# Layer-3 attention with its context products one batch later, and the routing's zero tails from two queues after the counts

### What is the reference?

```
# layer 2, feed-forward: each token goes to its 2 best of 16 banks
logits = tensor @ Wr + br;  probs = softmax(logits)
topv, topi = top_k(probs, 2)          # gate = topv at topi
h = relu(tensor @ W1[e] + b1[e]);  y = h @ W2[e] + b2[e]
out = sum over e of gate[e] * y[e]

# layer 3, attention: 16 heads of 8, 256 tokens in a sequence
g = sigmoid(x @ Wg + bg)
penalties = res(g_i, g_j) * clip((s - 2) ** (1 - g) + 2 - |i - j|, 1e-32, 1)
scores = q @ k.T / sqrt(8) + log(max(penalties, 1e-32))
ctx = softmax(scores) @ v
# every layer
x = x + attention(xn) * silu(ffn(xn))
```

### What was edited?

In the routing, the 16 zero tails no longer wait for the scatters: a function `zero_tails` waits for the counts only and is called by SyncE for the even banks and by ScalarE for the odd ones. In the attention of layer 3, `values(j)` moves from batch 2j + 2 to batch 2j + 3 (the last stays behind the last batch), PT has 16 slots instead of 12, and the copy of the context and the waits follow. The first table preload of ACT is taken out, ACT's exponential for the output gate moves ahead of the second query copy, DVE's multiply and add for the output move from behind batch 0 to ahead of the first maximum, and on POOL the copy of X moves ahead of the batches and the gate product from batch 6 to batch 5.

```diff
--- before.py
+++ after.py
@@ -228,8 +228,8 @@
     return n // (2 * NB), n // 2 % NB, n % 2
 
 
-def att_buffers(nc, ctx, tag, **more):
-    return buffers(nc, ctx, tag, QP=[NA, T], KP=[NA, 2, T], QM=[2, SEQ], PT=[PSLOTS, 2, SEQ], OS=[NA, T], LG=[T], RG=[NA, T],
+def att_buffers(nc, ctx, tag, slots=PSLOTS, **more):
+    return buffers(nc, ctx, tag, QP=[NA, T], KP=[NA, 2, T], QM=[2, SEQ], PT=[slots, 2, SEQ], OS=[NA, T], LG=[T], RG=[NA, T],
                    DT=[T], Z=[NA, T], **more)
 
 
@@ -246,6 +246,8 @@
 
 def att_tensor(nc, pe, s, c, w, b, PB, w_out, masked, beside=None, ahead=None):
     VT, MXP = c.VT, c.MXP
+    late = int(masked)
+    slots = (3 + late) * NR
 
     def scores(n):
         a, sq, i = batch(n)
@@ -264,8 +266,8 @@
 
     def turn_max(n):
         pe.wait_ge(s.max_taken, 2 * n + 2)
-        if n >= 3:
-            pe.wait_ge(s.ctx_copied, (n - 1) // 2)
+        if n >= 3 + late:
+            pe.wait_ge(s.ctx_copied, (n - 1 - late) // 2)
         for qt in range(2):
             last = nc.tensor.transpose(PB[:, 7, SEQ + qt * 128:SEQ + qt * 128 + 128], MXP[:, n % 2, qt, :], c.ident)
         last.then_inc(s.turned, 1)
@@ -301,7 +303,7 @@
             for kt in range(2):
                 for r in range(NR):
                     last = nc.tensor.matmul(PB[32 * r:32 * r + 32, 7, 0:SEQ], VT[:, 2 * sq + kt, 8 * a + 2 * r + i, :],
-                                            b.PT[:, (NR * (2 * j + i) + r) % PSLOTS, kt, :], start=i == 0 and kt == 0,
+                                            b.PT[:, (NR * (2 * j + i) + r) % slots, kt, :], start=i == 0 and kt == 0,
                                             stop=i == 1 and kt == 1, tile_position=(0, 32 * r))
         last.then_inc(s.ctx_ready, 1)
 
@@ -325,8 +327,8 @@
             if ahead:
                 ahead(1)
         scores_turned(n, 0)
-        if n and n % 2 == 0:
-            values(n // 2 - 1)
+        if n > 1 + late and n % 2 == late:
+            values((n - late) // 2 - 1)
         scores_turned(n, 1)
     if ahead:
         ahead(2)
@@ -380,12 +382,14 @@
 
 
 def att_scalar(nc, act, s, c, b, PB, link, beside=None, ahead=None):
+    late = int(ahead is not None)
+    slots = (3 + late) * NR
 
     def exps(u):
         act.wait_ge(s.st_ready, u + 1)
-        if u >= PSLOTS:
-            act.wait_ge(s.ctx_ready, (u - PSLOTS) // (2 * NR) + 1)
-        nc.scalar.activation(b.PT[:, u % PSLOTS].rearrange("p k q -> p (k q)"), PB[:, 4 + u % STBANKS, :],
+        if u >= slots:
+            act.wait_ge(s.ctx_ready, (u - slots) // (2 * NR) + 1)
+        nc.scalar.activation(b.PT[:, u % slots].rearrange("p k q -> p (k q)"), PB[:, 4 + u % STBANKS, :],
                              ACT.Exp).then_inc(s.exp_done, 1)
 
     def copy_context(j):
@@ -402,8 +406,8 @@
     for n in range(BATCHES):
         exps(NR * n)
         exps(NR * n + 1)
-        if n and n % 2 == 0:
-            copy_context(n // 2 - 1)
+        if n > 1 + late and n % 2 == late:
+            copy_context((n - late) // 2 - 1)
         exps(NR * n + 2)
         exps(NR * n + 3)
         if ahead:
@@ -445,7 +449,7 @@
         for q in range(pool_tiles(n), NR):
             u = NR * n + q
             dve.wait_ge(s.exp_done, u + 1)
-            pt = b.PT[:, u % PSLOTS]
+            pt = b.PT[:, u % (4 * NR)]
             nc.vector.tensor_tensor(pt, pt, pen[:, 2 * batch(n)[1]:2 * batch(n)[1] + 2, :], ALU.mult).then_inc(s.weighed_dve, 1)
 
     take_max(0)
@@ -788,6 +792,13 @@
         def of(i):
             return c._replace(X=b.X[:, i % 2, :], S=b.SI[:, i % 2, :], XN=b.XN[:, i % 2, :])
 
+        def zero_tails(eng, banks):
+            eng.wait_ge(s.zero_set, 1)
+            eng.wait_ge(s.tails_ready, 1)
+            for e in banks:
+                row = eng.value_load(tails[0:1, e:e + 1], min_val=0, max_val=E2 * REGION - 128)
+                eng.dma_start(xs_mid[bass.ds(row, 128), :], b.ZR[:]).then_inc(s.padded, 16)
+
         with nc.Block() as block:
             @block.sync
             def _(sp):
@@ -809,14 +820,9 @@
                     if i + 2 < CHUNKS:
                         sp.wait_ge(saved[i % 2], 32 * (i // 2 + 1))
                         load(i + 2)
+                zero_tails(sp, range(0, E2, 2))
                 sp.wait_ge(s.saved0, 16 * CHUNKS)
                 sp.wait_ge(s.saved1, 16 * CHUNKS)
-                sp.wait_ge(s.tails_ready, 1)
-                sp.wait_ge(s.scattered0, 16 * TT * CHUNKS)
-                sp.wait_ge(s.scattered1, 16 * TT * CHUNKS)
-                for e in range(E2):
-                    row = sp.value_load(tails[0:1, e:e + 1], min_val=0, max_val=E2 * REGION - 128)
-                    sp.dma_start(xs_mid[bass.ds(row, 128), :], b.ZR[:]).then_inc(s.padded, 16)
                 sp.wait_ge(s.padded, 16 * (E2 + 1))
 
             @block.tensor
@@ -879,6 +885,7 @@
                     if i < CHUNKS:
                         gate_exp(nc, act, s, c, i)
                         ln_scalar(nc, act, s, c, PB[:, 1:5], link, i)
+                zero_tails(act, range(1, E2, 2))
 
             @block.vector
             def _(dve):
@@ -1696,7 +1703,7 @@
 def layer3_attention(nc, c, w, r, it, h, PB, out=None):
     with ExitStack() as ctx:
         s = semaphores(nc, ctx, AHEAD_SEMS + ATT_SEMS + LINKS + OUT_SEMS)
-        b = att_buffers(nc, ctx, "l3" if out is None else "l3n")
+        b = att_buffers(nc, ctx, "l3" if out is None else "l3n", slots=4 * NR)
         o = out_buffers(c, h)
 
         with nc.Block() as block:
@@ -1732,17 +1739,16 @@
             @block.scalar
             def _(act):
                 link = Link(act, s.act_link)
-                act.preload_act_table_set(EXP_LN)
                 if out is not None:
                     output_log(nc, c, o, link).then_inc(s.go_logged, 1)
-                for a in range(NA):
-                    copy_query(nc, act, s, b, PB, a, c.bqs)
+                copy_query(nc, act, s, b, PB, 0, c.bqs)
+                if out is not None:
+                    act.wait_ge(s.go_arg, 1)
+                    nc.scalar.activation(o.G, o.G, ACT.Exp).then_inc(s.go_sigmoid, 1)
+                copy_query(nc, act, s, b, PB, 1, c.bqs)
                 copy_keys_scalar(nc, act, s, c, b, PB, w.ka)
                 act.wait_ge(s.yT_ready, 1)
                 nc.scalar.activation(c.Y[:], PB[:, 7, :], ACT.Copy).then_inc(s.y_copied, 1)
-                if out is not None:
-                    act.wait_ge(s.go_arg, 1)
-                    nc.scalar.activation(o.G, o.G, ACT.Exp).then_inc(s.go_sigmoid, 1)
 
                 def ahead(n):
                     if n == 0:
@@ -1777,14 +1783,14 @@
                     output_argument(nc, o).then_inc(s.go_arg, 1)
                 copy_keys_vector(nc, dve, s, c, b, PB, w.ka)
                 copy_values(nc, dve, s, c, w, PB, True)
+                if out is not None:
+                    dve.wait_ge(s.lo_ready, 1)
+                    dve.wait_ge(s.go_sigmoid, 1)
+                    link(nc.vector.tensor_tensor(o.L, o.L, o.G, ALU.mult))
+                    nc.vector.tensor_tensor(o.L, c.X[:], o.L, ALU.add).then_inc(s.xo_ready, 1)
 
                 def ahead(n):
-                    if n == 0 and out is not None:
-                        dve.wait_ge(s.lo_ready, 1)
-                        dve.wait_ge(s.go_sigmoid, 1)
-                        link(nc.vector.tensor_tensor(o.L, o.L, o.G, ALU.mult))
-                        nc.vector.tensor_tensor(o.L, c.X[:], o.L, ALU.add).then_inc(s.xo_ready, 1)
-                    elif n == 3:
+                    if n == 3:
                         dve.wait_ge(s.gate_log, 1)
                         nc.vector.scalar_tensor_tensor(out=c.gb[:], in0=c.Y[:], scalar=0.0, in1=c.ga[:], op0=ALU.min,
                                                        op1=ALU.subtract).then_inc(s.gate_arg, 1)
@@ -1806,21 +1812,22 @@
                 nc.gpsimd.tensor_copy(c.XN[:], h.XN[:]).then_inc(s.kept, 1)
                 pool.wait_ge(s.y_copied, 1)
                 nc.gpsimd.tensor_tensor(c.lnc[:], c.SI0[:], c.Y[:], ALU.mult).then_inc(s.product, 1)
+                if out is not None:
+                    pool.wait_ge(s.xo_ready, 1)
+                nc.gpsimd.tensor_copy(c.X[:], h.X[:]).then_inc(s.kept, 1)
                 for n in range(BATCHES):
                     sq = batch(n)[1]
-                    if n == NEXT_TOKENS:
-                        if out is not None:
-                            pool.wait_ge(s.xo_ready, 1)
-                        nc.gpsimd.tensor_copy(c.X[:], h.X[:]).then_inc(s.kept, 1)
+                    if n == NEXT_TOKENS - 1:
                         pool.wait_ge(s.product, 1)
                         pool.wait_ge(s.gate_sigmoid, 1)
                         link(nc.gpsimd.tensor_tensor(c.lnc[:], c.lnc[:], c.gb[:], ALU.mult))
+                    if n == NEXT_TOKENS:
                         pool.wait_ge(s.kept, 2)
                         nc.gpsimd.tensor_tensor(h.X[:], c.X1[:], c.lnc[:], ALU.add).then_inc(s.x_ready, 1)
```

(2 more changed lines are left out.)

### What does the profiler show before the change?

One profiled execution on the slowest core, in us unless ns is written; L12 is line 12 of the kernel. 1 busy time (PEld: TensorE's weight loads), 2 busy tenths in 40 slices (PEclk: granted clock), 3 DMA queues, 4 the chain that ended last, 5 costly groups with the idle time before them and its releaser, 6 DMA issues. The chain is left out here.

```text
span 3879.5 us, 54950 instructions
## 1 busy us (share of the span) xinstructions
PE 2980.5 (77%) x20444; PEld 1615.0 (42%) x20444; DVE 2281.2 (59%) x3194; ACT 1785.7 (46%) x3998; POOL 1167.8 (30%) x854
## 2 busy tenths in 40 slices
PE   6888888878533588888873888888878887887887
PEld 3444444444222144444441444444444444444443
DVE  3445444444256377787784665665656666665655
ACT  2333333343132355555552554645455464645555
POOL 0000000000224145455453534433442433443331
PEclk9888988998755699999986998979889898989889
DMA  2000000000032023333331000000000000001000
GB/s 104 8 8 5 3 8 8 5 8 3 35 102 70 31 78 87 88 88 85 83 99 38 7 7 9 7 4 12 1 15 1 9 7 9 6 1 15 1 4 4
DMA packets 82463, 112.59 MB, mean 29 GB/s; under 512 B 9952, under 2 KB 47328, under 8 KB 81632
## 3 DMA queue, kind: packets, MB, share of 16 engines
q1 hardware_dynamic: 76896, 98.83, 8.4%
q0 software_dynamic: 5376, 11.02, 1.2%
HBM read 82.55 MB, written 27.26 MB: 28 GB/s over the span
## 5 line engine op out<-in xcount | busy, mean ns | idle before, releaser
L1435 POOL TENSOR_TENSOR l_ST<-l_ST,l_CT 128x1024 f32<-128x1024 f32 x128 | 316.6, 2474 | 354.3 <-DVE l_ST L1374 354.3
L1374 DVE TENSOR_TENSOR_SCAN l_ST<-l_DA,l_DB 128x1024 f32<-128x1024 f32 x128 | 356.3, 2784 | 4.4
L430 DVE TENSOR_REDUCE keep_MXP<-PB 128x4 f32<-128x1024 f32 x256 | 301.1, 1218 | 73.6 <-PE PB L261 73.6
L725 POOL MEMSET l_KV<- 128x4 f32 x8 | 0.8, 106 | 890.0 <-POOLq L109 890.0
L1824 POOL TENSOR_TENSOR l3n_PT<-l3n_PT,ahead_PEN 128x512 f32<-128x512 f32 x154 | 201.8, 1334 | 146.2 <-ACT l3n_PT L388 146.2
L388 ACT ACTIVATE l_PT<-PB 128x512 f32<-128x512 f32 x288 | 156.4, 594 | 181.2 <-PE PB L288 181.2
L1368 DVE TENSOR_TENSOR l_DB<-PB,l_BT 128x1024 f32<-128x1024 f32 x128 | 155.2, 1213 | 137.2 <-PE PB L1134 137.2
L1297 ACT ACTIVATE l_DA<-PB,keep_aneg 128x510 f32<-128x510 f32 x256 | 161.2, 684 | 160.5 <-DVE l_ST L1374 85.0
L1134 PE MATMUL PB<-l_DL,consts 32*128 32x512 f32 x512 | 166.0, 686 | 54.2 <-ACT l_DA L1297 39.4
L388 ACT ACTIVATE l3n_PT<-PB 128x512 f32<-128x512 f32 x224 | 121.6, 594 | 181.1 <-PE PB L288 181.1
L2019 ACT ACTIVATE l3f_PP<-PB,l3f_MN 128x128 f32<-128x128 f32 x448 | 158.7, 374 | 80.2 <-DVE l3f_MN L2085 80.2
(11 more groups left out here) (539 smaller groups left out, 7055.2 us busy)
## 6 DMA issues: line engine op xcount, KB each, us to landing
l_WB<-in_w2f_dram SPq DMA_DIRECT2D x80, 320.0 KB, 3.0
l_WB<-in_w2f_dram SPq DMA_DIRECT2D x80, 258.0 KB, 2.7
l_XR<-xs_mid SPq DMA_DIRECT2D x80, 64.0 KB, 1.8
ys_mid<-l_YO SPq DMA_DIRECT2D x80, 64.0 KB, 2.8
s_mid<-keep_S SPq DMA_DIRECT2D x18, 256.0 KB, 2.1
w3fs<-in_w3f_dram SPq DMA_DIRECT2D x1, 3127.0 KB, 18.3
x_mid<-keep_X SPq DMA_DIRECT2D x10, 256.0 KB, 3.2
keep_XI<-in_x_dram SPq DMA_DIRECT2D x9, 256.0 KB, 3.2
```

The costliest lines, as they stand in the source:

```text
L430: nc.vector.tensor_reduce(dst[:, 2 * pair:2 * pair + 2, :, 16 + n % 2], PB[:, 2 * pair:2 * pair + 2, :].rearrange("p r (t k) -> p r t k", ...
L1374: nc.vector.tensor_tensor_scan(b.ST[:, g % RING].rearrange("p k t -> p (k t)"), b.DA[:, g % 2].rearrange("p k t -> p (k t)"), b.DB[:, g % ...
L1435: nc.gpsimd.tensor_tensor(b.ST[:, g % RING], b.ST[:, g % RING], b.CT[:, k % 2, :].unsqueeze(1).broadcast_to([128, 2, T]), ALU.mult).then_i ...
```

### How fast was the old version?

| what | value |
|---|---|
| time, median of 3 runs | 3876.86 us (3842.46 to 3881.36) |
| the profiled execution, its own time | 3881.32 us |
| span in the profile | 3879.5 us |
| PE busy | 2980.5 us (77%) |
| DVE busy | 2281.2 us (59%) |
| ACT busy | 1785.7 us (46%) |
| POOL busy | 1167.8 us (30%) |
| mean granted TensorE clock | 0.874 of full speed |

### What happened to the run time?

Faster: a run takes 2.4% less time than it did.

The changed kernel takes 3755.72 us (median of 10 runs, 3743.37 to 3801.01) where the kernel before takes 3842.48 us (10 runs, 3833.86 to 3881.36). The ratio is 0.9762, with a 95% interval of 0.9716 to 0.9809: 2.4% faster; by the medians it is 87 us, or 2.3%. The forecast was 3844 us, from a median that the ten runs have since put 34 us lower.

What follows compares the result with a forecast made beforehand. It took SyncE's late tails to bound the routing's end, and PE and DVE waiting for each other the layer-3 attention. 17.5 us once plus 2 us in 8 attentions (16) made about 33: 3877 becomes 3844 us, range 3808 to 3864.

Steps and rivals of the forecast that it cites:

- the output's work: Layer-3 attention: DVE's multiply and add ahead of the first maximum cost about 1.1 us instead of 1.73, saving 0.6 us.
- The routing: End of the routing block: zero tails without the wait, split over two queues, start the next block 17.5 us earlier, once.
- Value products a batch later: Layer-3 attention: batch 6 some 3.4 us shorter, batch 7 about 2.4 us longer, taken as 1 us gained an attention.
- The table load: Layer-3 attention, ACT's path to the first scores: the 1.28 us load, if not put back, saves perhaps 0.5 us.
- The end of the attention: Layer-3 attention, batch 7: the value products moved there make it longer by about 2.4 us.
- the way to slower: Values delay batch 7's last exponentials 3.4 us, DVE adds 1.4 us: some 38 us lost, 3897 us; slower by over 1%: 0.05.

### Why was the prediction wrong?

**The main cause.** The kernel became 2.4% faster (87 us) chiefly because TensorE now keeps its full clock through most of the layer-3 attentions, and it does so because the output's work was moved away from batch 0, behind which the multiply and the add on DVE held PE up in batch 1. In the trace of before, the three batches with value products run at a granted clock of 0.55 to 0.62 and take 8.2 to 9.0 us; in that of after they run at 1.00 and take 5.2 us in five of the seven attentions of the loop. With that work alone moved, on DVE, ACT and POOL, the kernel took 3787 us, 62 us under the median of before, a ratio of 0.9801 (0.9745 to 0.9858), and the seven attentions of the loop 482.5 us for 539.9. Put back in the changed kernel, it cost 46.5 us in those attentions (510.9 for 464.4), and the kernel took 3815 us. The parts of this work on the three engines were not moved one by one; that it is DVE's part rests on the trace of before, where PE waits for DVE in batch 1 and the clock has fallen by batch 2, while POOL's moved part stood in batch 6. That the clock carries most of this, and not the hold alone, is shown by two runs that move nothing. Idle matmuls in PE's waits of batches 0 and 1 of the kernel before brought the seven attentions to 495.0 us, though PE did more and DVE was as late; six idle matmuls taken out ahead of batch 0 of the changed kernel cost it 64.3 us in them (528.7 for 464.4), and its one run took 3837.58 us.

**The step that failed.** The prediction took the length of each batch from the trace of before as fixed, and so priced the output's move by PE's wait alone, at 0.6 us an attention. With only this move the seven attentions got 8.2 us shorter each: batch 1, which had the wait, got 2.3 us shorter, and most of the rest comes from batches behind it that then run at the full clock. The forecast gain was 33 us, the measured one 87. The time of 3755.72 us lies 52 us under the range of 3808 to 3864 us; that the median it started from was 34 us too high explains only a part of this.

**The routing: direction right, the size a little off.** The prediction had the zero tails, no longer waiting and split over two queues, end before the last scatter, and put the next block 17.5 us earlier. The tails did end earlier, but the block became 13.8 us shorter. The missing 4 us are at GpSimd's end of the block, which no row of the page shows, but which the trace's own records of the sequencers have. Before (start, us, engine, instruction, line):

```
1255.47 5.28 GpSimd DRAIN L791
1272.68 0.33 Sync DMA_DIRECT2D L819 xs_mid<-l2r_ZR
1274.43 0.01 Sync DRAIN L791
```

After:

```
1216.64 0.97 GpSimd DMA_INDIRECT L1000 xs_mid<-l2r_XR,places
1219.13 5.28 GpSimd DRAIN L802
1224.57 0.02 Sync EVENT_SEMAPHORE L802
```

GpSimd drains for 5.28 us once its last scatter has landed. Before, that lay hidden under SyncE's 16.70 us of tails; after, it ends the block. What was left out is that the block doesn't end with the landing of the last scatter when the tails are gone.

**Value products a batch later: small alone, as forecast, but priced at the lower clock.** The prediction took 3.36 us for the value products, let only one of three such batches become shorter, and made it 1 us an attention. 3.36 us is their price at the lower clock; at the full clock they take 1.93 us, and a batch with them takes 5.2 us where one without takes 4.9. Two signs stood in the trace of before and were not read: the granted clock in the value batches (0.55 to 0.60), and the first attention, which has no output work, runs at 1.00 and needs 35.6 us from its first turned maximum to its last, where the others need 45.9 to 46.6 us. The prediction also said that the products were not waiting for the weights, PT; that holds only at the lower clock. With the output work alone moved, PE waited 0.71 us for POOL in front of them, and in the first attention of the trace of before 0.7 us for POOL already. The later place takes that wait away: the first attention, which kept the full clock in both kernels, went from 65.2 to 62.6 us, and as far down (62.3 us) with the later place as the only change. Alone it was worth 3.4 us in the seven attentions, 0.5 us each, and the kernel's time did not tell it from nothing (3839.77 us, ratio 0.9921 to 1.0005). Beside the moved output work, the later place and the table preload taken out were together worth 18.1 us more (482.5 to 464.4).

**The output's work: sign right, size far too small.** The prediction gave 0.6 us an attention: 1.73 us of hold saved, 1.1 us lost ahead of the first maximum. It also counted this for eight attentions, and the first has no output work. With the work alone moved, it was 8.2 us an attention (57.4 / 7). The batch that had the hold went from 6.68 to 4.34 us, some 2.3 us; ahead of the first maximum nothing was lost, since the multiply and the add take 0.68 and 0.69 us there instead of 1.05 and 1.65. In the changed kernel DVE even stood 0.98 us behind them waiting for the scores; with the work alone moved it went straight on, and the part before the first turned maximum was not longer for it (next paragraph). The rest, near 5.6 us, is the next two value batches at the full clock, 8.98 to 6.00 and 8.49 to 5.86 us.

**The table load.** The prediction gave 0.5 us. From the projection to the first turned maximum, the seven attentions took 74.5 us before, 72.5 with the output work alone moved and 71.1 in the changed kernel, so 0.2 us an attention would be left for the load. But this part moves by more without it: with the value products alone moved and the load in place it took 71.5 us, and with the load gone and the output's work in its old place 67.3. The load was not taken out alone, and no run here shows what it is worth.

**The end of the attention.** The prediction had batch 7 longer by 2.4 us and named this as the way to slower. What follows the last turn took 146.5 us for 140.7 in the seven attentions, 0.8 us each, which the shorter batches outweigh many times.

**What isn't settled.** Which waits bring the clock down is not known. Idle matmuls changed it for the better in two runs, but not by a rule that these traces give. With the hold filled by six of them PE was busy for 5.15 of the 6.50 us of batch 1 in two attentions alike, and the clock fell behind it in one and stayed in the other; it fell in five of seven. With the gaps filled too, the first attention lost the full clock that it had kept with less work. The trace of after has two attentions with 39.4 us from the first turned maximum to the last, among those of 33.0 to 34.6, with the same instructions: in these two both value batches ran at 0.60. Nor is it known whether DVE's part of the output's work would have done alone. The section on oscillation of the clock in the Trainium skill, page TensorE: Matmul & The Clock Gate (HAM oscillation — how this bites in real kernels), describes PE falling back to the lower clock again and again within a kernel, there through waits for DMA. The trace of before agrees that it alternates, 0.60 and 1.00 from batch to batch, but here the DMA share in these stretches is 0.00 to 0.01, and PE's waits are for DVE and ACT.

### What carries over to other kernels?

Before a batch is priced by the durations of a trace, read the granted clock of that very stretch: where it is low, PE's durations are not fixed, and a change that shortens PE's waits a few microseconds earlier can be worth several times the wait it takes away (8.2 us for 2.3 here). Where the clock alternates, compare with an undisturbed instance of the same code; it shows what the full clock would give. And when a wait at the end of a block is taken out, look for what had been running under it on every engine, drains included.

### What did the runs show of the hardware that was not expected?

- TensorE's clock fell though PE's longest wait was 1.33 us: in the kernel with the value products alone moved, PE was busy for 3.82 of the 6.50 us of batch 1, at a granted clock of 1.00, and the next batch had 0.52.
- Six idle bf16 matmuls, 1.46 us of PE time in a place where PE waits anyway, decide over 64.3 us in seven attentions (one execution of either kernel).
- Value batches at the lower clock cost 3.6 us more than batches without them (8.5 for 4.9), at the full clock 0.3 us (5.2 for 4.9): there they fill time in which PE otherwise waits, 3.46 us busy of 4.90.
- GpSimd's drain behind indirect scatters took 5.28 us at the end of the block in both kernels.
- Layers 0 and 1, the same code in all kernels, took 1043 us at a mean granted clock of 0.88 in one execution and 1007 us at 0.90 in another, on one core.
